# A hybrid scan / attention / MoE block: projection, scan addition, statistics, normalisation and router logits in rounds of eight tiles, constants kept in SBUF

## What was changed

Attention's last block is gone. Its projection is done in the second FFN's routing block, straight from the attention result, which now lies in memory by token tile (`sh.comb`), without the copy of heads into `c`. The scan's scaled addition is done in the first FFN's routing block. In both, addition, statistics, merging, root, normalisation, transposes and logits go in four rounds of eight tiles, and TensorE and ScalarE take a round's transposes one round later; the loops are unrolled. Normalisation moves from VectorE (subtract, multiply) to ScalarE (scale and bias), and the transposed rows are copied once instead of twice. The bias of attention's projection is added by GpSimd at the start of the attention groups. In the slot map the one-hot of tiles and `token_at` change their layout from [portion, tile, choice] to [choice, tile], and one of the products moves from VectorE to GpSimd. All constants and weights of both routing blocks and of attention's blocks are loaded once, in the first block. ScalarE's gate exponential moves behind the portions.

```diff
+            for dst, name in sh.KEPT:
+                sp.dma_start(dst[:], args[name]).then_inc(kept_in, 16)
+            for dst, name in sh.KEPT_SPREAD:
+                sp.dma_start(dst[:], args[name].partition_broadcast(P)).then_inc(kept_in, 16)
...
-            dve.wait_ge(ssq_ready, CHUNKS)
-            nc.vector.tensor_scalar(ssq[:], ssq[:], 1.0 / D_INNER, EPS, ALU.mult, ALU.add).then_inc(rms_done, 1)
-            dve.wait_ge(rms_done, 2)
-            nc.vector.reciprocal(rms[:], rms[:]).then_inc(rms_done, 1)
-            dve.wait_ge(rms_done, 3)
-            dve.wait_ge(proj_ready, TILES)
-            for t in range(TILES):
-                nc.vector.scalar_tensor_tensor(X[:, t, :], proj[:, t, :], rms[:, t:t + 1], X[:, t, :], ALU.mult,
-                                               ALU.add).then_inc(res_done, 1)
-            dve.wait_ge(res_done, TILES)
 
...
-        at_place = sb("at_place", [P, PORTIONS, P, PORTION], BF16)
-        at_tile = sb("at_tile", [P, PORTIONS, SLOT_TILES, PORTION], BF16)
-        token_at = sb("token_at", [P, PORTIONS, 2, SLOT_TILES, PORTION], BF16)
+        at_place = sh.big[:].bitcast(BF16).rearrange("p (c n k) -> p c n k", c=PORTIONS, k=PORTION)
         place_nos = sb("place_nos", [P, P, PORTION], BF16)
-        tile_nos = sb("tile_nos", [P, SLOT_TILES, PORTION], BF16)
+        at_tile = sb("at_tile", [P, CHOICES, SLOT_TILES], BF16)
+        token_at = sb("token_at", [P, CHOICES, 2, SLOT_TILES], BF16)
...
+        pC2 = [pH[s][:].rearrange("p (j n) -> p j n", j=GROUP) for s in range(2)]
+        pR = [pH[2 + s][:].rearrange("p (j n) -> p j n", j=GROUP) for s in range(2)]
...
+        ROUND = 2
+        RES_ADDS = 1 if tag == "f2" else GROUP
+        ROUNDS = STEPS // ROUND
+        AFTER_ATTENTION = tag == "f2"
...
-            with pool.Fori(0, STEPS // 2) as i:
-                for s in range(2):
-                    n = i * 2 + s
-                    pool.wait_ge(h_ready, n * GROUP + GROUP)
-                    x = X[:, ds(n * GROUP, GROUP), :]
-                    nc.gpsimd.tensor_tensor(x, x, bs2[:].unsqueeze(1).broadcast_to([P, GROUP, D]),
-                                            ALU.add).then_inc(biased, 1)
+            for n in range(STEPS):
+                pool.wait_ge(h_ready, n * GROUP + GROUP)
+                x = X[:, n * GROUP:(n + 1) * GROUP, :]
+                nc.gpsimd.tensor_tensor(x, x, bs2[:].unsqueeze(1).broadcast_to([P, GROUP, D]), ALU.add).then_inc(biased, 1)
+
+            for c in range(PORTIONS):
+                part = slice(c * PORTION, (c + 1) * PORTION)
+                pool.wait_ge(route, ROUTE_PLACED + 2 * c + 1)
+                nc.gpsimd.tensor_tensor(token_at[:, part, 0, :], at_tile[:, part, :],
+                                        spread(choice_no[:, part], SLOT_TILES), ALU.mult).then_inc(at_choice, 1)
...
-            def rows_and_logits(n, i, s):
-                if known(n, 0, STEPS):
-                    pe.wait_ge(hT_ready, less(n, 1) * 2)
-                    pe.wait_ge(h_ready, n * GROUP + GROUP)
-                    for j in range(GROUP):
-                        t = nc.tensor.transpose(pT[s][:, j * P:(j + 1) * P], h[:, s, j, :], sh.ident[:])
-                    t.then_inc(hT_psum, 1)
-                if known(n, 1, STEPS + 1):
-                    pe.wait_ge(hT_ready, n * 2)
-                    pe.wait_ge(logits_ready, less(n, 2))
-                    for j in range(GROUP):
-                        t = nc.tensor.matmul(pL[1 - s][:, j * EXPERTS:(j + 1) * EXPERTS],
-                                             hTs[:, 1 - s, j * P:(j + 1) * P], Wr[:], start=True, stop=True)
-                    t.then_inc(logits_psum, 1)
-            in_pairs(pe, STEPS, 1, rows_and_logits)
+            def comb_transpose(n):
+
+                if n >= 2:
+                    pe.wait_ge(comb_ready, n - 1)
+                b, c = n // 2, n % 2
+                for j in range(GROUP):
+                    heads = sh.comb[:, c * GROUP + j, b * (HEADS // HG):(b + 1) * (HEADS // HG), :].rearrange("p g c -> p (g c)")
+                    t = nc.tensor.transpose(pC2[n % 2][:, j, :], heads, sh.ident[:])
+                t.then_inc(comb_psum, 1)
+
+            def residual(n):
+                pe.wait_ge(comb_ready, n + 1)
+                if n >= 2:
+                    pe.wait_ge(res_added, (n - 1) * RES_ADDS)
+                for j in range(GROUP):
+                    t = nc.tensor.matmul(pR[n % 2][:, j, :], cT[n % 2][:, j, :], sh.Wo[:], start=True, stop=True)
+                t.then_inc(res_psum, 1)
+
+            def h_transpose(n):
+                if n >= 2:
+                    pe.wait_ge(hT_ready, n - 1)
+                pe.wait_ge(h_ready, n * GROUP + GROUP)
+                for j in range(GROUP):
+                    t = nc.tensor.transpose(pT[n % 2][:, j * P:(j + 1) * P], h[:, n % 2, j, :], sh.ident[:])
+                t.then_inc(hT_psum, 1)
+
+            def logits(n):
+                pe.wait_ge(hT_ready, n + 1)
+                if n >= 2:
+                    pe.wait_ge(logits_ready, n - 1)
+                for j in range(GROUP):
+                    t = nc.tensor.matmul(pL[n % 2][:, j * EXPERTS:(j + 1) * EXPERTS],
+                                         hT[:, (n * GROUP + j) * P:(n * GROUP + j + 1) * P], Wr[:], start=True, stop=True)
+                t.then_inc(logits_psum, 1)
+
+            for q in range(ROUNDS + 1):
+                if AFTER_ATTENTION and q < ROUNDS:
+                    comb_transpose(2 * q)
+                    comb_transpose(2 * q + 1)
+                    residual(2 * q)
+                    residual(2 * q + 1)
+                if q >= 1:
+                    h_transpose(2 * q - 2)
+                    h_transpose(2 * q - 1)
+                    logits(2 * q - 2)
+                    logits(2 * q - 1)
+            pe.wait_ge(hT_ready, STEPS)
+            pe.wait_ge(logits_ready, STEPS)
...
-                for k in range(PORTION):
-                    last = nc.tensor.matmul(pM, at_place[:, c, :, k], token_at[:, c, :, :, k], start=(c == 0 and k == 0),
-                                            stop=(c == PORTIONS - 1 and k == PORTION - 1))
+                for k in range(c * PORTION, (c + 1) * PORTION):
+                    last = nc.tensor.matmul(pM, at_place[:, c, :, k - c * PORTION], token_at[:, k, :, :], start=(k == 0), stop=(k == CHOICES - 1))
...
-            act.wait_ge(merged, MERGE_STEPS)
-            act.wait_ge(consts, 1)
-            nc.scalar.activation(std[:], var[:], ACT.Sqrt, scale=1.0 / D, bias=eps[:]).then_inc(std_done, 1)
-            act.wait_ge(w_in, W_LOADS)
-            with act.Fori(0, STEPS // 2) as i:
-                for s in range(2):
-                    n = i * 2 + s
-                    act.wait_ge(hT_psum, n + 1)
-                    act.wait_ge(logits_psum, i * 2 + max(s - 1, 0))
-                    nc.scalar.copy(hTs[:, s, :], pT[s][:]).then_inc(hT_ready, 1)
-                    nc.scalar.copy(hT[:, ds(n * GROUP * P, GROUP * P)], pT[s][:]).then_inc(hT_ready, 1)
+            def comb_copy(n):
+                act.wait_ge(comb_psum, n + 1)
+                if n >= 2:
+                    act.wait_ge(res_psum, n - 1)
+                nc.scalar.copy(cT[n % 2][:], pC2[n % 2]).then_inc(comb_ready, 1)
+
+            def deviations(q):
+                span = slice(q * ROUND * GROUP, (q + 1) * ROUND * GROUP)
+                act.wait_ge(merged, (q + 1) * MERGE_STEPS)
+                nc.scalar.activation(std[:, span], var[:, span], ACT.Sqrt, scale=1.0 / D, bias=eps[:]).then_inc(std_done, 1)
+
+            def normalised(n):
+                act.wait_ge(rstd_done, (n // ROUND + 1) * 2)
+                if n >= 2:
+                    act.wait_ge(hT_psum, n - 1)
+                    act.wait_ge(h_out[n % 2], n // 2 * 16)
+                for j in range(GROUP):
+                    t = n * GROUP + j
+                    nc.scalar.activation(h[:, n % 2, j, :], X[:, t, :], ACT.Identity, scale=rstd[:, t:t + 1],
+                                         bias=shift[:, t:t + 1]).then_inc(h_ready, 1)
+
+            def h_copy(n):
+                act.wait_ge(hT_psum, n + 1)
+                nc.scalar.copy(hT[:, n * GROUP * P:(n + 1) * GROUP * P], pT[n % 2][:]).then_inc(hT_ready, 1)
+
+            if not AFTER_ATTENTION:
+                act.wait_ge(rms_done, 1)
+                nc.scalar.activation(rms[:], sh.ssq[:].rearrange("p b c -> p (b c)"), ACT.Sqrt).then_inc(rms_done, 1)
+            for q in range(ROUNDS + 1):
+                if AFTER_ATTENTION and q < ROUNDS:
+                    comb_copy(2 * q)
+                    comb_copy(2 * q + 1)
+                if q >= 1:
+                    h_copy(2 * q - 2)
+                    h_copy(2 * q - 1)
+                if q < ROUNDS:
+                    deviations(q)
+                    normalised(2 * q)
+                    normalised(2 * q + 1)
...
-            for t in range(TILES):
```

(174 more changed lines are left out.)

118 lines of the change are left out of this document (11 added, 107 removed).

## What the kernel has to compute

```python
x = L0_attn_a_u
x = x + scan(_layernorm(x))        # Mamba-like scan, gated, RMS-normalised, projected
x = x + ffn(_layernorm(x))
x = x + attention(_layernorm(x))   # 16 heads of 8, causal, then out @ out_w.T + out_b
x = x + ffn(_layernorm(x))         # same weights as the first ffn
...
def ffn(x):
    ys = _geglu(xf @ Ws1 + bs1) @ Ws2 + bs2
    logits = (xf @ Wr + br) / TAU
    top_val, top_idx = jax.lax.top_k(logits, 2)      # 2 of 12 experts
    top_w = jax.nn.softmax(top_val, axis=-1)
    ...
    h = jnp.einsum('nd,edh->enh', xf, We1) + be1[:, None, :]
    yE = jnp.einsum('enh,ehd->end', _geglu(h), We2) + be2[:, None, :]
    return ys + jnp.einsum('end,ne->nd', yE, w)
```

## Baseline

| | us |
|---|---|
| median of 3 runs | 1502.85 |
| lowest, highest | 1498.97, 1508.33 |
| the profiled execution, its own time | 1507.77 |
| its span | 1506.0 |
| mean granted clock | 0.858 |

### Its profile

One profiled execution on the slowest core, in us unless ns is written; L12 is line 12 of the kernel. 1 busy time (PEld: TensorE's weight loads), 2 busy tenths in 40 slices (PEclk: granted clock), 3 DMA queues, 4 the chain that ended last, 5 costly groups with the idle time before them and its releaser, 6 DMA issues. The chain is left out here.

```text
span 1506.0 us, 35402 instructions
## 1 busy us (share of the span) xinstructions
PE 1196.5 (79%) x9904; PEld 846.0 (56%) x9905; DVE 1064.3 (71%) x2322; ACT 826.3 (55%) x1961; POOL 610.2 (41%) x715
## 2 busy tenths in 40 slices
PE   4578787838799999363699898989997587999991
PEld 3266566735599999131233333333334455999991
DVE  4599988676366666484989797979950563666665
ACT  4435644523266666252278787878885232666660
POOL 0077767820177777100012122222223211677771
PEclk9678988958699999566599999999998566999996
DMA  2000000026011111276112121211200160111116
GB/s 77 0 1 1 0 0 1 1 61 225 11 49 51 52 51 47 82 233 187 24 25 46 25 46 25 42 28 25 45 5 4 53 232 10 45 52 51 51 51 175
DMA packets 83527, 82.53 MB, mean 55 GB/s; under 512 B 17666, under 2 KB 67714, under 8 KB 83430
## 3 DMA queue, kind: packets, MB, share of 16 engines
q1 hardware_dynamic: 69478, 59.19, 14.2%
q0 software_dynamic: 9728, 19.94, 4.1%
q10 hardware_dynamic: 4224, 2.10, 0.5%
HBM read 51.89 MB, written 29.23 MB: 54 GB/s over the span
## 5 line engine op out<-in xcount | busy, mean ns | idle before, releaser
L2019 DVE TENSOR_REDUCE ag_cand<-ag_pM 128x8 f32<-128x1024 f32 (+2 forms) x288 | 339.0, 1221 | 47.2 <-PE ag_pM L1846 21.4
L1975 ACT ACTIVATE ag_Pt<-ag_pS 128x512 f32<-128x512 f32 x576 | 309.7, 600 | 83.8 <-PE ag_pS L1864 77.6
L720 POOL DMA_INDIRECT f_xg<-h_rows,f_source x152 | 147.5, 970 | 162.1 <-DVE f_source L1076 109.9
L1838 PE MATMUL ag_pM<-a_k,a_q 48*128 48x128 bf16 (+3 forms) x1152 | 175.2, 292 | 29.1 <-DMA a_k<-qk_parts 17.1
L1864 PE MATMUL ag_pS<-a_q,a_k 51*128 51x512 bf16 (+3 forms) x768 | 189.2, 339 | 10.2 <-issue 9.1
L1904 PE MATMUL ag_pO<-ag_Pt,a_vg 128*32 128x256 f32 (+2 forms) x2304 | 181.7, 399 | 0.4 <-POOL ag_Pt L1797 0.4
L1797 POOL TENSOR_SCALAR_AFFINE_SELECT ag_Pt<-ag_Pt 128x512 f32<-128x512 f32 (+1 forms) x96 | 75.7, 789 | 231.2 <-ACT ag_Pt L1975 230.0
L1864 PEld LDWEIGHTS ag_pS<-a_q,a_k 51*128 51x128 bf16 x768 | 56.7, 95 | 139.6 <-ACT ag_Pt L1975 114.3
L1838 PEld LDWEIGHTS ag_pM<-a_k,a_q 48*128 48x128 bf16 x1152 | 65.3, 98 | 52.4 <-DVE ag_cand L2019 29.2
L1296 DVE SCALAR_TENSOR_TENSOR f1e_act_r<-f1e_pA,f1e_w,f1e_gl 128x128 f32<-128x128 f32 x228 | 66.0, 345 | 38.4 <-ACT f1e_gl L1256 38.4
L564 DVE SCALAR_TENSOR_TENSOR m_acc<-m_pre,m_conv_w,m_acc 128x512 f32<-128x512 f32 x96 | 88.7, 924 | 0.6
(11 more groups left out here) (351 smaller groups left out, 2818.4 us busy)
## 6 DMA issues: line engine op xcount, KB each, us to landing
f_W<-in_We SPq DMA_DIRECT2D x8, 1152.0 KB, 11.1
qk_parts<-aq_part SPq DMA_DIRECT2D x16, 384.0 KB, 2.9
a_q<-qk_parts SPq DMA_DIRECT2D x32, 192.0 KB, 3.8
a_k<-qk_parts SPq DMA_DIRECT2D x32, 192.0 KB, 4.2
f_We<-in_We SPq DMA_DIRECT2D x8, 576.0 KB, 12.4
aq_back<-results SPq DMA_DIRECT2D x16, 256.0 KB, 3.2
qk_parts<-aq_part SPq DMA_DIRECT2D x16, 256.0 KB, 3.5
st_back<-results SPq DMA_DIRECT2D x16, 256.0 KB, 5.3
```

The lines of the kernel that those rows point to most:

```text
L720: nc.gpsimd.indirect_dma_start(sh.xg[j % UNROLL][:], None, sh.h_dram, bass.IndirectOffsetOnAxis(ap=sh.source[:, j:j + 1], axis=0)).then_in ...
L1838: t = nc.tensor.matmul(pM[p][:, r, at * P:(at + count) * P], q[s][rows, j, qt * P:(qt + 1) * P], k[s][rows, j, first * P:(first + count) * ...
L1975: nc.scalar.activation(Pt[u % UNIT_SLOTS][:, r, :], pS[slot][:], ACT.Exp, scale=SCALE).then_inc(s_taken, 1)
L2019: nc.vector.tensor_reduce(out, src, AX, ALU.max).then_inc(m_taken, 1)
```

## Measured

Run time went down by 3.4%.

| | before | after |
|---|---|---|
| median | 1505.59 us (4 runs) | 1453.91 us (4 runs) |
| lowest, highest | 1498.97, 1513.83 | 1453.18, 1457.77 |
| ratio, 95% interval | | 0.9659, 0.9606 to 0.9713 |
| profiled execution, time and span | 1507.77, 1506.0 | 1453.18, 1451.4 |

What follows compares the result with a forecast made beforehand. Chains between engines, not one busy engine, were taken to bound the kernel where the change acts. Terms 8 + 14 + 10 + 2 - 2 = 32 us off; with some loss to longer unrolled code 1473 us, range 1457 to 1492.

Steps and rivals of the forecast that it cites:

- slot map: Slot map in each FFN: contiguous moving operand, 0.18 us a matmul instead of 0.285; 5 us sooner each, 10 us in all.
- its charge: Slot map: tile one-hot loses its layout on VectorE and one product goes to GpSimd; costs perhaps 1 us each time.
- attention to second FFN: Seam from attention to second FFN, 66.5 us: rounds of 11 us and 8 us of tail, 52 us; 14 us less.
- kept constants: Three block starts: constants kept remove small waits, about 2 us.
- scan to first FFN: Seam from scan to first FFN, 43.9 us: four rounds of 7 us and a tail of 8 us, 36 us; 8 us less.
- The bias additions at attention's start: Attention's start: the bias additions moved there lie in GpSimd's idle time; no cost entered in the sum.
- longer unrolled code: Whole kernel: some loss to longer unrolled code, mentioned with the 1473 us; the prediction states no separate size.
- The way to a slower kernel: VectorE's rounds: GpSimd's work stretches VectorE's, one-hots slow, map keeps its pace; all given back, 1510 us; no chance of its own.

## Looking back

### Why the prediction was too cautious

The main causes of the 51.7 us are two pieces of TensorE's work. Attention's projection cost 31.9 us as a block in which TensorE waited at every step for a copy by ScalarE, most of the time at half its clock. With the copies of the heads gone and the next transposes issued ahead, the attention result laid out to suit and nothing else changed, it took 17.6 us, and with the weights kept and the bias added earlier as well 13.0 us. (The rewritten block alone brought the whole kernel to 0.994 of its time, 0.9917 to 0.9962, which is 9 us: some 5 us of the block's gain did not show at the end. The old block took 29.5 us in another trace, so a part of that may be chance; the rest is open.) And the slot map's matmuls read a strided operand at 0.285 us each; contiguous, at 0.077 us, which took 15.9 us off the two maps. Third come the two routing blocks, 5.9 us each, from the rounds and what came with them.

By the traces the stretches that the change touches lost 7.5 + 16.8 + 4.9 + 20.0 = 49.2 us, where 32 us had been forecast, and 1473 us for a measured 1453.9. The range began at 1457 and missed. Of the 17 us between the two sums the slot map with its charge has 8.8, attention to second FFN 6.0 and the kept constants 2.9; scan to first FFN was 0.5 less than forecast. So the step that failed is the slot map's price of a matmul, 0.18 us where 0.077 was measured, and behind it the gain of the projection, which was put down to the fused rounds.

- Scan to first FFN, forecast 8 us off: right in size, 7.5 us. Its reading missed what gave it. With the scaled addition put back into the scan's block the stretch was 40.6 us, against 38.9 fused and 46.4 before. So 5.9 us came from the routing block alone (rounds of eight, normalisation on ScalarE, one copy instead of two, constants present); which of these was not tested. Fusing gave 1.6 us, hardly more than the same code varied between traces (38.9 to 39.9).
- Attention to second FFN, forecast 14 us off with rounds of 11 us and a tail of 8: 20.0 us. The rounds were well read (10.8, 10.8 and 10.1 us, tail 7.9), but the first needs only 7.6 us: its copies don't stand behind a normalisation of 3.2 us on ScalarE, and its 16 projection matmuls run at the full clock (2.05 us against 3.78). The larger error was in the account of the gain, which named the fused rounds. With the projection in its own block, written without copies and with transposes ahead, the stretch was 42.2 us, 4.9 us shorter than fused. In the fused rounds the projection matmuls wait 6.7, 2.6 and 2.6 us for ScalarE's copy, which stands behind the round before it: addition, statistics, root and normalisation. It is this waiting and not the clock: over the whole stretch the granted clock was 0.75 fused and 0.70 with the block of its own.
- Slot map, forecast 10 us off for both FFNs together at an estimated 0.18 us a matmul: this is the term that was mis-sized, and the step that failed. The mechanism, a strided operand that holds TensorE back, was right. Measured were 7.3 and 9.5 us, 16.8 in all, at 0.077 us a matmul (0.139 at the half clock). The layout alone in the kernel before took 15.9 us off the two maps and the kernel to 0.9906 of its time (0.9872 to 0.994); the old map put into the kernel after brought 15.9 us back in the maps and the kernel to 1472.9 us. The Trainium skill's page Advanced Engine Details and Errata, section Memory Cachelines, says that SBUF has lines of 16 bytes and that going to another line with each access costs speed; before, neighbouring columns lay 32 bytes apart, after, 2, and the trace agrees: 0.285 against 0.077 us.
- The charge of 1 us a map for VectorE's slower one-hot and the product on GpSimd: the one-hot went from 0.79 to 1.43 us, the product from 0.78 to 3.13 us, and the map still got shorter, since its matmuls no longer set the pace. With the product back on VectorE the kernel took 1456.6 us (ratio 0.9673 against 0.9659), no difference that can be told. The Trainium skill's page VectorE: DVE Perf Modes, section The perf-mode tier table, gives 1224 ns for a 16-bit tensor_tensor of 2048 columns in its double mode; the one-hot of places, 2048 columns, takes 1.22 us here, so for that operand the trace agrees; the one-hot of tiles, now with a broadcast innermost, no longer shows such a pace: 1216 columns in 1.43 us.
- Constants kept, forecast 2 us: at attention's start alone 4.9 us (21.2 to 16.3). With only attention's constants kept it was 18.5 us, 2.7 us off; 1.8 of them are the four loads that the queue no longer issues ahead of the data. Of the other 2.2 us, 1.3 is ScalarE's table load: at 622.35, behind the first statistics, before, and at 590.86, at the block's start, after. That the removed waits let it move up is argued: with the wait for the weights gone and the one for a constant of the normalisation left, it still stood behind the statistics (614.52).
- The bias additions at attention's start were put at nothing, since GpSimd is idle there. They cost about 1.5 us: from the last piece of q and k to the first matmul of the groups it took 12.8 to 13.4 us in the four traces with the additions in their old place and 14.1 to 15.5 in the four with them here. In each of these four, one of the first eight loads, which SyncE issues while the additions run, took 1.2 to 1.9 us to issue, where every other of them, in all eight traces, takes 0.35 to 0.43; that would explain 0.7 to 1.5 us, and is argued from the rows, not tested. The 2 us allowed for longer unrolled code show nowhere: all the rest of the span is 1.4 us longer, as much as this part alone.
- The way to a slower kernel, GpSimd stretching VectorE's work, shows in single rows but never carried the sum. A batch of four additions took 2.7 to 3.1 us beside GpSimd's bias addition and 1.1 us without it, and a tile one-hot 2.84 us beside GpSimd's product and 1.42 without.
- Not foreseen, and not a cause: the scan took 6.8 us less in the profiled pair, and between 240.4 and 252.6 us over eight traces of both sorts, with the granted clock.

### What to carry to other kernels

Before two phases are fused, write each so that TensorE never waits for its own previous step: dropping a staging copy and issuing the next transposes ahead shortened a block of 31.9 us by 14.3 (some 2 us of that may be chance), while fusing the same work into rounds with statistics and normalisation gave back 4.9. Look at what a matmul reads, not only at how many columns: a small bf16 matmul whose moving operand steps 32 bytes from column to column is worth a new layout even where VectorE then needs nearly twice as long to write it. And attribute by stretches cut at the same events in both traces, and over several executions, before a saving is given to an edit.

### What the runs showed of the hardware

- The strided moving operand (bf16, 32 bytes a step, 152 columns) set a pace of 0.285 to 0.291 us a matmul whether the granted clock was 0.99 or 0.62; contiguous the same matmul followed the clock, 0.077 us at the full level (2.4 GHz) and 0.139 us at the half level (1.2 GHz). The weights kept their 32-byte step, and the mean time of a load stayed at about the same, 147 ns before and 151 ns after.
- At the half clock a step of the old projection block took 3.6 us and at the full clock 2.27 us, by the same instructions. TensorE fell to half after pausing 4.5 us for a load, and was still there 23 us later, after being busy 18.58 of 23 us; in the rewritten block, busy almost without a gap, the full clock was back from about 1151 us on, though the pause ahead of it was as long (4.48 us). The Trainium skill's page TensorE: Matmul & The Clock Gate, section What's actually happening, says that the gate sets the clock by how busy TensorE is; the rows of the rewritten block agree (2.00 of 2 us busy before it rose). How long the old chain stays at half the rows do not explain: it was 24, 17 and 10 us in three traces.
- An addition of GpSimd beside other engines was not free: VectorE's batch of additions went from 1.1 to 2.7 us and more, its one-hot from 1.42 to 2.84 us, and one issue of a load by SyncE from 0.42 to between 1.16 and 1.89 us.
- The scan, unchanged, took between 240.4 and 252.6 us as its granted clock lay between 0.90 and 0.84.
